# Two graph layers on one core: where the transposes of the adjacency matrix and of L come from

**Trace summary.** The page is one execution under the profiler, slowest core; times in us unless marked ns, Lnnn a source line. Parts: engine busy times, 40 slices in busy tenths (PEclk is TensorE's granted clock), DMA queues, the critical chain, the costliest instruction groups (busy, mean ns, idle before and its releaser), DMA issues.

```text
span 442.8 us, 6133 instructions
## 1 busy us (share of the span) xinstructions
PE 428.5 (97%) x2112; PEld 218.0 (49%) x2112; DVE 253.5 (57%) x802; ACT 179.9 (41%) x339; POOL 56.6 (13%) x82
## 2 busy tenths in 40 slices
PE   6999999999999999999999999999999999999992
PEld 5555455644444565444445544444564444334771
DVE  5886734658582354577334558552455638344875
ACT  5423221221972111268220024842111276995494
POOL 1000000001700000071000004400000160000453
PEclk9999998999999999999999999999999999999997
DMA  8220000003080000024300003170000001000066
GB/s 226 56 41 1 0 2 0 0 2 92 4 187 4 0 2 0 21 75 123 67 0 0 0 0 95 47 143 0 0 0 0 0 23 72 1 1 0 22 174 184
DMA packets 35312, 18.46 MB, mean 42 GB/s; under 512 B 17231, under 2 KB 34270, under 8 KB 34782
## 3 DMA queue, kind: packets, MB, share of 16 engines
q1 hardware_dynamic: 34228, 17.70, 15.6%
q10 hardware_dynamic: 1066, 0.53, 0.4%
HBM read 5.64 MB, written 4.19 MB: 22 GB/s over the span
## 4 chain that ended last, share of the span: by engine, by line
PE 76%; issue 9%; DVE 9%; ACT 3%; POOL 1%; DVEq 0%; ACTq 0%; POOLq 0%
PE banks L919 21%; PE banks L920 21%; PE banks L921 21%; PE banks L1194 4%; PE banks L970 1%; DVE stats L803 1%; PE banks L1125 1%; PE banks L1198 1%; ACT s L472 1%; PE banks L1151 1%; DVE stats L826 1%; DVE feats L747 1%; DVE s L799 1%; DVE x_nodes L646 1%; POOL rstd L347 1%
## 5 line engine op out<-in xcount | busy, mean ns | idle before, releaser
L347 POOL TENSOR_TENSOR rstd<-var,half 128x4 f32<-128x4 f32 (+1 forms) x26 | 30.0, 1153 | 285.7 <-DVE var L813 272.4
L920 PE MATMUL banks<-coef,feats 128*128 128x384 f16 x192 | 63.4, 330 | 0.0
L921 PE MATMUL banks<-coef,feats 128*128 128x384 f16 x192 | 63.3, 330 | 0.0
L919 PE MATMUL banks<-coef,feats 128*128 128x384 f16 x192 | 63.3, 330 | 0.0
L747 DVE SCALAR_TENSOR_TENSOR feats<-banks,feats 128x512 f16<-128x512 f32 x40 | 26.6, 687 | 51.6 <-ACT feats L448 51.6
L771 DVE SCALAR_TENSOR_TENSOR s<-banks,bias 128x256 f32<-128x256 f32 x64 | 27.2, 425 | 44.0 <-PE banks L921 43.5
L919 PE MATMUL banks<-m_pow,x_nodes 128*128 128x512 f16 x128 | 48.6, 379 | 0.0
L921 PE MATMUL banks<-m_pow,x_nodes 128*128 128x512 f16 x128 | 48.5, 379 | 0.0
L920 PE MATMUL banks<-m_pow,x_nodes 128*128 128x512 f16 x128 | 48.5, 379 | 0.0
L458 ACT ACTIVATE s_x<-s 128x512 f16<-128x512 f32 x16 | 10.1, 630 | 89.8 <-DVE s L775 89.8
L448 ACT ACTIVATE feats<-banks 128x512 f16<-128x512 f32 x40 | 23.9, 597 | 50.9 <-PE banks L921 50.3
(11 more groups left out here) (190 smaller groups left out, 719.1 us busy)
## 6 DMA issues: line engine op xcount, KB each, us to landing
s<-in_x SPq DMA_DIRECT2D x16, 256.0 KB, 3.8
x_all<-s_x SPq DMA_DIRECT2D x4, 1024.0 KB, 5.3
out<-feats SPq DMA_DIRECT2D x14, 256.0 KB, 2.8
z_all<-in_adj SPq DMA_DIRECT2D x4, 256.0 KB, 3.4
out<-feats ACTq DMA_DIRECT2D x2, 256.0 KB, 3.1
z_all<-in_L_gnn_W SPq DMA_DIRECT2D x2, 128.0 KB, 4.0
z_all<-in_L_gnn_w SPq DMA_DIRECT2D x1, 64.0 KB, 1.8
z_all<-in_L_gnn_fc_in_w SPq DMA_DIRECT2D x1, 64.0 KB, 5.3
```

The lines of the kernel that those rows point to most:

```text
L347: pool.tensor_tensor(rstd[:, q, a:e], var[:, q, a:e], half[:, a:e], ALU.pow).then_inc(rstd_ready, 1)
L919: pe.matmul(dst, sta[0], mov[0], start=first, stop=False)
L920: pe.matmul(dst, sta[0], mov[1], start=False, stop=False)
L921: return pe.matmul(dst, sta[1], mov[0], start=False, stop=last)
```

**Old kernel.**

| what | value |
|---|---|
| time, median of 3 runs | 444.8 us (444.51 to 444.92) |
| the profiled execution: its own time, its span | 444.99 us, 442.8 us |
| busy share of TensorE (PE) | 97% |
| busy share of VectorE (DVE) | 57% |
| busy share of ScalarE (ACT) | 41% |
| mean granted TensorE clock | 0.989 |

**Computes.**

```python
# layer 0: eight Euler steps of a graph ODE
h = x @ fc_in_w.T + fc_in_b
alph = sigmoid(alpha_train)[:, None]
w_eff = (w * clip(d, 0, 1)) @ w.T
for _ in range(8):
    ax = einsum('nm,bmd->bnd', adj, h)
    h = h + 0.125 * (alph * 0.5 * (ax - h) + h @ w_eff - h + x)
x = layernorm(x + h)
# layer 1: a graph convolution with two batch norms
A = adj + eye(512)
deg = A.sum(0) + A.sum(1) - diagonal(A)
A_hat = A * rsqrt(deg)[:, None] * rsqrt(deg)[None, :]
agg = einsum('nm,bmd->bnd', A_hat, x).reshape(-1, 128)
o = batchnorm(relu(batchnorm(agg @ W1.T + b1)) @ W2.T + b2)
x = layernorm(x + o)
```

**Change tried.** The row of a, repeated in all partitions, is made by four float32 products of ones with diag(a) in bank 6, and ScalarE copies it out. adj is transposed by TensorE in 16 pieces, one tile of adj after the other. VectorE multiplies each transposed tile by the row of a, which gives L transposed up to its diagonal, and adds the block of diag(c). ScalarE copies that into the high half, and VectorE takes the low half as a difference. The copy of the transposed adj with its column sums follows in the same loop, and the transposition and the copies that stood behind `y1_3` are gone. Products from `w12` to `u` get other banks.

```diff
 # plan of banks
-    PLAN = ([("rows1", 7), ("wt", 0)] + [(f"m1_{t}", 1 + t) for t in range(T)] + [("r", 7), ("pow0", 2), ("pow1", 3)]
+    PLAN = ([("rows1", 7), ("wt", 0), ("arow", 6)] + [(f"at_{t}", 1 + t) for t in range(T)]
+            + [("r", 7), ("pow0", 2), ("pow1", 3)]
...
 # ScalarE
             act.wait_ge(a_ready, 1)
+            take("arow", a_row)
             for t in range(T):
                 act.wait_ge(adj_loaded[t], 16)
                 act.activation(l_sb[:, t, :], adj_sb[:, t, :], ACT.Copy,
                                scale=small[:, 2, t:t + 1]).then_inc(l_scaled, 1)
             for t in range(T):
-                take(f"m1_{t}", m_pow[:, 0, 0, t, :])
+                act.wait_ge(l_t_ready, t + 1)
+                act.activation(m_pow[:, 0, 0, t, :], l_t[:, t, :], ACT.Copy).then_inc(act_read, 1)
                 act.wait_ge(l_ready, t + 1)
                 act.activation(l_split[:, 0, t, :], l_sb[:, t, :], ACT.Copy).then_inc(l_hi, 1)
+                act.wait_ge(at_scaled, t + 1)
+                act.activation(at_sb[:, t, :], room(f"at_{t}"), ACT.Copy,
+                               accum_out=col_sum[:, t:t + 1]).then_inc(act_read, 1)
...
-            for t in range(T):
-                act.wait_ge(matmuls_done, U[f"at_{t}"] + 1)
-                act.activation(at_sb[:, t, :], room(f"at_{t}"), ACT.Copy,
-                               accum_out=col_sum[:, t:t + 1]).then_inc(act_read, 1)
 # VectorE
-            dve.wait_ge(diag_c_ready, 1)
-            for t in range(T):
+            def transposed(t):
+                dve.wait_ge(matmuls_done, U[f"at_{t}"] + 1)
+                dve.tensor_tensor(l_t[:, t, :], room(f"at_{t}"), a_row, ALU.mult).then_inc(at_scaled, 1)
+                block_t = l_sb[:, t, t * P:(t + 1) * P]
                 dve.wait_ge(l_scaled, t + 1)
-                block_t = l_sb[:, t, t * P:(t + 1) * P]
                 dve.tensor_tensor(block_t, block_t, diag_c[:, t, :], ALU.add).then_inc(l_ready, 1)
-                lo_of(f"m1_{t}", (m_pow[:, 0, 0, t, :], m_pow[:, 0, 1, t, :]))
+                block_t = l_t[:, t, t * P:(t + 1) * P]
+                dve.wait_ge(at_scaled, t + 1)
+                dve.tensor_tensor(block_t, block_t, diag_c[:, t, :], ALU.add).then_inc(l_t_ready, 1)
+
+            def split(t):
+                dve.wait_ge(act_read, act_nth[f"m1_{t}"])
+                dve.tensor_tensor(m_pow[:, 0, 1, t, :], l_t[:, t, :], m_pow[:, 0, 0, t, :], ALU.subtract)
                 dve.wait_ge(l_hi, t + 1)
                 dve.tensor_tensor(l_split[:, 1, t, :], l_sb[:, t, :], l_split[:, 0, t, :],
                                   ALU.subtract).then_inc(l_lo, 1)
+                dve.wait_ge(act_read, act_nth[f"at_{t}"])
+                dve.memset(scratch[:, 8 + t:9 + t], 0.0).then_inc(bank_read, 1)
+
+            dve.wait_ge(act_read, act_nth["arow"])
+            dve.memset(scratch[:, 12:13], 0.0).then_inc(bank_read, 1)
+            dve.wait_ge(diag_c_ready, 1)
+            transposed(0)
+            for t in range(1, T):
+                transposed(t)
+                split(t - 1)
+            split(T - 1)
 # TensorE
             pe.wait_ge(diag_a_ready, 1)
-            for m in range(T):
-                for t in range(T):
-                    if m == 0:
-                        pe.wait_ge(adj_loaded[t], 16)
-                    pe.matmul(room(f"m1_{m}")[:, t * P:(t + 1) * P], adj_sb[:, t, m * P:(m + 1) * P], diag_a[:, t, :],
-                              start=(t == 0), stop=False)
-                if m == 0:
-                    pe.wait_ge(diag_c_ready, 1)
-                pe.matmul(room(f"m1_{m}")[:, m * P:(m + 1) * P], ident[:], diag_c[:, m, :],
-                          start=False, stop=True).then_inc(matmuls_done, 1)
+            for t in range(T):
+                mm = pe.matmul(room("arow")[:, t * P:(t + 1) * P], ones[:], diag_a[:, t, :], start=True, stop=True)
+            mm.then_inc(matmuls_done, 1)
+            for t in range(T):
+                pe.wait_ge(adj_loaded[t], 16)
+                for m in range(T):
+                    mm = pe.transpose(room(f"at_{m}")[:, t * P:(t + 1) * P], adj_sb[:, t, m * P:(m + 1) * P], ident[:])
+                    if t == T - 1:
+                        mm.then_inc(matmuls_done, 1)
...
             for k in range(T):
                 pe.wait_ge(l_lo, k + 1)
-                pe.wait_ge(bank_read, U[f"m1_{k}"] + 1)
...
-            for m in range(T):
-                free(f"at_{m}")
-                for t in range(T):
-                    mm = pe.transpose(room(f"at_{m}")[:, t * P:(t + 1) * P], adj_sb[:, t, m * P:(m + 1) * P], ident[:])
-                mm.then_inc(matmuls_done, 1)
```

More of the change, by code:

```diff
@@ L58, in resnorm_kernel @@
     assert D == P and GB * P == N == 512 and K3 * K3 == COEFS and T == 4
-    PLAN = ([("rows1", 7), ("wt", 0)] + [(f"m1_{t}", 1 + t) for t in range(T)] + [("r", 7), ("pow0", 2), ("pow1", 3)]
+    PLAN = ([("rows1", 7), ("wt", 0), ("arow", 6)] + [(f"at_{t}", 1 + t) for t in range(T)]
+            + [("r", 7), ("pow0", 2), ("pow1", 3)]
             + list(zip([f"m2_{t}" for t in range(T)], (0, 5, 6, 1)))
             + [("pow2", 4), ("rows2", 7), ("y1_0", 2), ("y1_1", 3), ("f0", 0), ("f1", 5), ("f2", 6),
[2 rows of a table removed]
+               ("y1_2", 1), ("y1_3", 7), ("w12", 4),
+               ("y2_0", 2), ("y2_1", 3), ("y2_2", 0), ("y2_3", 5), ("c0", 6), ("c1", 1), ("c2", 7), ("u", 4), ("g", 2),
                ("m3_0", 3), ("m3_1", 4), ("m3_2", 5), ("m3_3", 6), ("dinv", 7)]
@@ L181, in resnorm_kernel @@
         r_pow = setup_view(EULER_STEPS * D)
-        dinv_diag = setup_view(T * P).rearrange("p (t m) -> p t m", t=T)
         adj_diag = setup_view(T * P).rearrange("p (t m) -> p t m", t=T)
@@ L196, in resnorm_kernel @@
         diag_a = setup_view(T * P).rearrange("p (t m) -> p t m", t=T)
+        a_row = setup_view(N)
         diag_c = setup_view(T * P).rearrange("p (t m) -> p t m", t=T)
+        dinv_diag = diag_a
+        l_t = s01[:, 0]
         y_full = s01[:, :, :, :].rearrange("p k t c -> p (k t c)").rearrange("p (q h n) -> p q h n", q=2, h=HT)
@@ L225, in resnorm_kernel @@
         diag_c_ready = sem("diag_c_ready")
+        at_scaled = sem("at_scaled")
+        l_t_ready = sem("l_t_ready")
         l_hi = sem("l_hi")
@@ L372, in _ @@
                     layernorm_columns(q, k * len(FIN_STEPS) + n, rows, fin_var, fin_rstd, fin_shift)
-        act_order = ([f"m1_{t}" for t in range(T)] + [f"m2_{t}" for t in range(T)] + [f"y1_{b}" for b in range(GB)]
-                     + [f"at_{t}" for t in range(T)] + ["w12"] + [f"y2_{b}" for b in range(GB)]
+        act_order = (["arow"] + [name for t in range(T) for name in (f"m1_{t}", f"at_{t}")] + [f"m2_{t}" for t in range(T)] + [f"y1_{b}" for b in range(GB)]
+                     + ["w12"] + [f"y2_{b}" for b in range(GB)]
                      + [f"c{i}" for i in range(K3)] + [f"m3_{t}" for t in range(T)])
@@ L706, in _ @@
             y_low("y1_3", 1, 3)
-            for t in range(T):
-                dve.wait_ge(act_read, act_nth[f"at_{t}"])
-                dve.memset(scratch[:, 8 + t:9 + t], 0.0).then_inc(bank_read, 1)
             dve.wait_ge(act_read, act_nth["w12"])
```

**Forecast.** TensorE was taken to bound the kernel: an r product 2.3 us late, less 1.75 us given back, leaves +0.6 us, plus perhaps 0.8 us of slow clock at even odds; 445.6 us predicted, range 443.8 to 447.3.

**After the run.** The edit hardly moved the run time (+0.29%).

| what | before | after |
|---|---|---|
| time, median of 20 runs each | 444.89 us (443.96 to 445.81) | 446.36 us (444.90 to 446.71) |
| ratio after to before, 95% interval | | 1.0029 (1.0020 to 1.0038) |
| the profiled execution: its own time, its span | 444.99, 442.8 us | 446.67, 444.6 us |
| busy TensorE, VectorE | 428.5, 253.5 us | 427.9, 256.2 us |

A forecast was written before the change was run, and what follows sets the result against it.

The forecast's parts named there:

- TensorE is the bound, and 1.75 us come back: Whole kernel: TensorE busy almost without a gap from 6 us; moving adj's 16 late transpositions to the front gives back 1.75 us.
- The first transposed tile at 10.35 us: Early transpositions: about half of 16 pieces at the slow rate, first tile whole near 10.35 us, all near 10.6 us.
- VectorE needs 9.4 us for four tiles: Splits ahead of the squaring: three 0.62 us and two 0.21 us passes, 2.3 us a tile, ending near 19.8 us.
- TensorE waits for r until 20.15 us: After two squaring rounds, done at 19.0 us, TensorE waits; the r product moves from 17.82 to 20.15 us, 2.3 us late.
- The slow clock, even odds, 0.8 us: Round 0 of the squaring: idle 3 us may slow TensorE; perhaps 0.8 us remains after the r wait absorbs about 1 us.
- 445.6 us in all: Whole kernel's forecast time, range 443.8 to 447.3 us; faster 0.16, within 0.2% 0.38, slower 0.46.
- Later products find VectorE in time: Squaring rounds 2 and 3 and the later small products should find VectorE just in time; no added delay named.
- The way to the faster side: transpositions at the full rate from the start: Early transpositions fast throughout: VectorE begins nearly 2 us earlier, r no longer waits, 443.2 us; faster overall 0.16.

The follow-up runs named there:

- a third kernel: The changed kernel with the 16 late transpositions of adj put back behind y1_3, unread, and nothing added in TensorE's idle time: 446.58 us.

**Why the prediction was right.**

The forecast was a small loss, 445.6 us in a range of 443.8 to 447.3; the kernel took 446.36 us against 444.89. The main cause: the early transpositions let VectorE begin only at 10.94 us, so that TensorE's squaring of L began at 14.29 us and not at 12.65 us, and the 2.4 us for which TensorE stood idle were followed by a stretch at the 1.2 GHz level, 15.3 to 18.7 us. Together they put the first product of the powers of r, two rounds into the squaring, 3.5 us later (21.33 against 17.82 us); leaving out the late transpositions gave back 1.75 us; the span grew by 1.8 us. Both halves of the cause were taken away in turn. With the transpositions ordered so that VectorE begins at 9.02 us, and ScalarE's list put in order, the squaring began at 12.38 us and the time was 443.90 us; with matmuls in TensorE's idle time the slow stretch was gone from the trace and the time was 444.99 us.

Point by point ("f0" stands for the products of the powers of r with the input weights, behind the squaring):

- **TensorE is the bound, and 1.75 us come back.** Right. From f0 to the first transposition of coefficients it is 17.76 us after and 19.51 us before. With the block put back into a kernel whose clock stayed high in the squaring, it was 19.51 us again.
- **The first transposed tile at 10.35 us.** Too early by 0.6 us for the traced execution. I took half of the 16 pieces at the fast rate; in the trace 13 of them took 2.79 us, 0.21 us each, all slow. It differs from execution to execution: in two kernels with the same instructions up to there VectorE began at 10.46 and 10.10 us.
- **VectorE needs 9.4 us for four tiles.** It took 8.9 us (10.94 to 19.80 us). The forecast's own terms, three passes of 0.62 us and two of 0.21 us, make 2.28 us a tile and 9.1 us for four, so the sum was wrong too. By luck the two errors cancel, and r was scaled when the sum said, near 20 us.
- **TensorE waits for r until 20.15 us.** Right where the clock stays high; in the traced execution of the changed kernel the slow stretch made the r product later still. With eight matmuls in the idle time (and the late transpositions put back) VectorE began at 10.95 us, as in the changed kernel, and the r product waited for it until 20.25 us. With r made early as well as those matmuls it started at 19.21 us, without a wait, and f0 came 0.8 us earlier.
- **The slow clock, even odds, 0.8 us.** The right mechanism and the right size, weighted too low. The slow stretch made rounds 0 and 1 longer by 1.87 us (7.04 against 5.17). In the kernel just named, with the same start of VectorE and a high clock, f0 began at 32.62 us and in the changed kernel at 33.46 us: 0.84 us is the price, and the other 1.0 us took the place of the wait for r, as forecast. Both traces of the changed kernel have the slow stretch. In a third kernel, the same up to f0, TensorE stood idle for 2.92 us and its clock stayed high, so it is not certain.
- **445.6 us in all.** The terms named, 444.8 + 0.6 us and half of 0.8, make 445.8; where 0.2 us went is not said. With the 0.8 us in full the sum is 446.2 us, and 446.36 was measured.
- **Later products find VectorE in time.** Right: from the r product to f0 it is 12.13 against 12.14 us.
- **The way to the faster side: transpositions at the full rate from the start.** No trace shows it. The earliest start of VectorE with this order of the pieces was 10.04 us. Matmuls put into the idle time before 6 us left the pieces at 0.21 us in the trace. The early start that this way supposed was to be had by another: with the pieces ordered by output tile VectorE starts at 9.02 us. That alone brought 444.96 us, because ScalarE's four scalings then held the first high half back to 11.10 us, and the clock fell in the squaring; with those ahead of its copy of the row of a, the time was 443.90 us, and with r early too 443.32 us.

So the idea of the change is worth 1.75 us, and its cost is an order: the transposition loop completes all tiles at its end, ScalarE's list puts a wait ahead of work that could run, and r stands behind the splits on VectorE.

What stays open: times of most of these kernels fall into levels 1 to 2 us apart. Twelve executions were traced; eleven show a second slow stretch of the clock, between 66 and 74 us, with 393.3 to 393.4 us from the coefficients to the end. The one without it took 391.7 us there, 1.7 us less, which is also the step between the changed kernel's levels of 446.7 and 445.0 us. The clock of the single executions agrees: its mean was 0.991 or 0.992 in its five executions near 445.0 us and 0.984 to 0.988 in the others. So this stretch very likely makes these levels, but only one trace lacks it. What decides whether the clock falls, there or in the squaring, was not shown.

**What to carry to other kernels.**

When work moves from the bottleneck engine to one with slack, look at when the other engine can start and at what stands ahead on each list: here 1.75 us saved on TensorE was lost to a product that came 3.5 us later, through a late start and the slow clock behind it. A loop that fills several tiles should finish the first one first, and work that needs no new input should stand ahead of the wait. Count the idle time of TensorE twice: once as a gap, and once as the risk of a stretch at the lower clock, here 0.84 us net, behind a gap of 2.4 us.

**What the runs showed of the hardware.**

- The clock fell after the work had resumed: matmuls ran at 0.22 us from 14.29 to about 15.2 us and then at 0.43 us up to 18.65 us, while TensorE was busy without a gap. A matmul at full rate right behind a gap does not mean that the gap was free. Nor does every gap bring a fall: in a kernel that is the same up to there, 2.92 us without work were followed by a squaring at a granted clock of 1.00 throughout.
- The early pieces change rate at different moments though the instructions up to there are the same: from 8.05 us on, 13 transpositions took 2.79 us in the changed kernel, and 14 took 2.42 us and 2.05 us in two kernels that differ from it only later. The Trainium skill, page TensorE: Matmul & The Clock Gate, section What's actually happening, says that the activity monitor runs on its own and does not start with the kernel, so that the point of change varies from run to run; these traces agree.
- In the kernel before, the granted clock reads 1.00 over the first 12 us although a 128-column float32 piece takes 0.26 us at 6 us and 0.11 us from 10.2 us on: ahead of the first recorded change the durations tell the rate, not that column.
